# Causal attention with 64-row fp32r scores and a ring of three banks, and a feed-forward in pieces of 128 columns

### What does this kernel compute?

```python
# x: (2, 2048, 256); local layers: 8 heads of 64, window 128, HID = 682; causal: 16 heads of 16, latent 64
def causal(x):
    c_q, c_kv = x @ W_dq, x @ W_dkv                      # 256 -> 64 each
    Q, K, V = c_q @ W_uq, c_kv @ W_uk, c_kv @ W_uv       # 64 -> 16 heads x 16
    s = einsum('bqhd,bkhd->bhqk', Q, K) / 4, causal mask, softmax over 2048 keys
    return (attn @ V) @ W_o

def layer(x):
    ...                                                  # local attention
    h = layernorm(shift_token(x)) @ w1 + b1
    a, g = split(h, 2)                                   # 682 columns each
    return x + (a * gelu(g)) @ w2 + b2

x = x + 0.5 * two_layers(layernorm(x))
x = x + causal(layernorm(x))
x = x + 0.5 * two_layers(layernorm(x))
```

### What does the change do?

In the causal stage queries and keys come from TensorE already transposed: the latent (`CT`, now all 2048 tokens of a batch) is multiplied by the weights, repeated three times for each head (`WQ`). ScalarE evicts the result and GpSimd makes an fp32r high part and, with a factor of -1 or 0 for each row, the low part, so that 64 rows of fp32r hold high, low, high (16 rows each) and 2 rows for the maximum in two parts. Two heads lie in one tile, in rows 0 to 63 and 64 to 127, and their score products are issued one behind the other. Chunks are pairs of heads, and chunks, projections, values, maxima and outputs share a ring of three banks (4, 5, 6); the VectorE splitting, placing and the TensorE transposes of the parts are gone. The plan has new costs and places. In the feed-forward the 682 columns are one piece of 42 and five of 128; the small piece has both halves in one product (rows 0 to 41 and 64 to 105) and two products instead of three in the second matmul, whose last piece is issued for both output halves at the end.

```diff
-PIECE = [HID // NC + (c < HID % NC) for c in range(NC)]
-PIECE_AT = [sum(PIECE[:c]) for c in range(NC)]
-W1C = PIECE_AT[-1] + HID + P
+FULL = P * (NC - 1)
+TAIL = HID - FULL
+PIECE = [TAIL] + [P] * (NC - 1)
+PIECE_AT = [FULL] + [P * c for c in range(NC - 1)]
+TG = 64
+W1C = 2 * FULL + P
...
-TERMS = 6
-NSTG = 8
-KS = TERMS * CD
-MROWS = 3 * HG
+KS = 48
+KR = 64
...
+    parts = np.zeros((P, P))
+    for h in (0, KR):
+        parts[h + 2 * CD:h + 3 * CD, 0] = -1.0
+        parts[h + KS:h + KS + 2, 0] = -1.0
+        parts[h + CD:h + 2 * CD, 1] = -1.0
+        parts[h + KS:h + KS + 2, 2] = 1.0
...
-        PROJECT_AT = ((0, 1), (6, 7), (11, 12), (18, 19))
-        TURN_AT = ((3, 4, 5, 5), (9, 9, 10, 11), (14, 15, 16, 17), (21, 22, 23, 24))
-        FIRST_PROJECT_AT = ((0, 0), (2, 2), (5, 5), (9, 10))
-        FIRST_TURN_AT = ((1, 1, 1, 1), (3, 3, 4, 4), (7, 7, 8, 8), (12, 13, 14, 15))
+        PROD_AT = ((0, 1), (4, 6), (9, 11), (17, 19))
+        VALS_AT = (2, 13)
+        FIRST_PROD_AT = ((0, 0), (2, 2), (5, 5), (9, 9))
+        FIRST_VALS_AT = (1, 8)
...
+        RING = (4, 5, 6)
+        PV = 7
+        BANKS_OF = dict(chunk=2, prod=2, vals=1, maxima=1, flip=1, norm=1, out=1)
+        BY_ACT = ("prod", "vals", "maxima")
...
-                    for s in (1, 0):
-                        a = s * HID + PIECE_AT[c]
+                    for s in (1, 0) if c else (0,):
+                        a = s * FULL + PIECE_AT[c] if c else 2 * FULL
...
-                    for ch in range(KD):
-                        if not first:
+                    for c, ch in [(c, ch) for cs in (range(NC - 1), (NC - 1,)) for ch in range(KD) for c in cs]:
+                        z = PIECE[c]
+                        if c == 0 and not first:
                             pe.wait_ge(y_added, W(2, n - 1, ch + 1))
-                        for c in range(NC):
-                            z = PIECE[c]
-                            if ch == 0:
-                                pe.wait_ge(ag_low, W(NC, n, c + 1))
+                        if ch == 0:
+                            pe.wait_ge(ag_low, W(NC, n, c + 1))
+                        cs = slice(ch * P, (ch + 1) * P)
+                        if c == 0:
+                            mm(banks[:, 6 + ch, :], w2_hi[0:TG + z, c, cs], AG_hi[0:TG + z, c, :], start=True, stop=False)
+                            mm(banks[:, 6 + ch, :], w2_lo[0:z, c, cs], AG_hi[0:z, c, :], start=False, stop=False)
+                        else:
                             for i, (w, h) in enumerate(((w2_hi, AG_hi), (w2_hi, AG_lo), (w2_lo, AG_hi))):
-                                last = mm(banks[:, 6 + ch, :], w[0:z, c, ch * P:(ch + 1) * P], h[0:z, c, :],
-                                          start=(c == 0 and i == 0), stop=(c == NC - 1 and i == 2))
-                        last.then_inc(w2_ready, 1)
+                                last = mm(banks[:, 6 + ch, :], w[:, c, cs], h[:, c - (h is AG_lo), :], start=False,
+                                          stop=(c == NC - 1 and i == 2))
+                        if c == NC - 1:
+                            last.then_inc(w2_ready, 1)
...
+                def take_ring(kind, v, it):
+                    at = USES[kind].index((it, 0))
+                    last = [USES[kind][j - len(RING)] for j in range(at, at + BANKS_OF[it[0]]) if j >= len(RING)]
+                    if at < len(RING) and kind != PROLOGUE:
+                        pe.wait_ge(ring_dve, before_slot(N_DVE, kind, v))
+                        pe.wait_ge(ring_act, before_slot(N_ACT, kind, v))
+                    by_dve = [x for x in last if x[0][0] not in BY_ACT]
+                    by_act = [x for x in last if x[0][0] in BY_ACT]
+                    if by_dve:
+                        wait_alone(pe, ring_dve, freed_by_dve(kind, v, *by_dve[-1]))
+                    if by_act:
+                        wait_alone(pe, ring_act, freed_by_act(kind, v, by_act[-1][0]))
...
-                    if what == "project":
-                        _, m, hf = it
-                        i = turn(kind, v, it)
-                        pe.wait_ge(c_ct, v * 4 + m + 1)
-                        take_shared(i)
-                        for r in range(2):
-                            last = mm(shared[:, r * 192:(r + 1) * 192], CT[:, (2 * hf + r) * P:(2 * hf + r + 1) * P],
-                                      WB[:, ds((v % NG) * 192, 192)], start=True, stop=True)
-                        last.then_inc(shared_full, 1)
-                    elif what == "turn":
-                        _, m, s, hh = it
-                        i = turn(kind, v, it)
-                        if s == hh == 0:
-                            pe.wait_ge(c_placed, v * 28 + (7 * m + 7))
-                        take_shared(i)
+                    if what == "prod":
+                        _, m, pair = it
+                        if m == pair == 0:
+                            wait_alone(pe, c_ct, v + 1)
+                        take_ring(kind, v, it)
+                        for s in range(2):
+                            rows = slice(DC * s, DC * s + DC)
+                            last = mm(banks[:, ring_bank(kind, it, s), :], WQ[par][rows, pair * P:(pair + 1) * P], CT[rows, m * BLK:(m + 1) * BLK],
+                                      start=True, stop=True)
+                        last.then_inc(ring_full, 1)
+                    elif what == "vals":
+                        half = it[1]
+                        take_ring(kind, v, it)
+                        bank = banks[:, ring_bank(kind, it), :]
+                        for t in range(8):
+                            last = mm(bank[:, t * HG * CD:(t + 1) * HG * CD], CT[DC:P, (8 * half + t) * P:(8 * half + t + 1) * P],
+                                      WQ[par][DC:P, 2 * P:2 * P + HG * CD], start=True, stop=True)
+                        last.then_inc(ring_full, 1)
+                    elif what == "chunk":
+                        _, i, qb, r, kc, pair = it
+                        w = BLK if kc < qb else (r + 1) * P
+                        if (r, kc) == (0, 0):
+                            wait_alone(pe, c_split, v * 8 + (2 * qb + pair + 1))
+                        take_ring(kind, v, it)
                         for h in range(2):
-                            for r in range(4):
-                                last = nc.tensor.transpose(shared16[0:KS, h * BLK + r * P:h * BLK + (r + 1) * P],
-                                                           STG[:, s, r * HG + 2 * hh + h, 0:KS], identb)
-                        last.then_inc(shared_full, 1)
-                    elif what == "chunk":
-                        _, i, qb, r, kc, h = it
-                        w = BLK if kc < qb else (r + 1) * P
-                        bank = banks[:, 4 + i % 2, :]
-                        if (r, kc, h) == (0, 0, 0):
-                            pe.wait_ge(shared_kept, turn(kind, v, ("turn", qb, 1, 1)) + 1)
-                        if kind != PROLOGUE or i >= 2:
-                            pe.wait_ge(s1_max, v * 160 + (i - 1))
-                        last = mm(bank[:, 0:w], QT[par][0:KS, h, (4 * qb + r) * P:(4 * qb + r + 1) * P],
-                                  KTc[par][0:KS, h, kc * BLK:kc * BLK + w], start=True, stop=(kc < qb))
+                            rows = slice(KR * h, KR * h + KR)
+                            last = mm(banks[:, ring_bank(kind, it, h), 0:w], QT[par][pair][rows, (4 * qb + r) * P:(4 * qb + r + 1) * P],
+                                      KTc[par][pair][rows, kc * BLK:kc * BLK + w], start=True, stop=(kc < qb))
                         if kc == qb:
-                            last = mm(bank[:, r * P:(r + 1) * P], identb, causal_qb, start=False, stop=True)
-                        last.then_inc(s1_ready, 1)
+                            for h in range(2):
+                                last = mm(banks[:, ring_bank(kind, it, h), r * P:(r + 1) * P], identb, causal_qb, start=False, stop=True)
+                        last.then_inc(ring_full, 1)
...
-                        hd = 2 * hp + h
-                        bank = banks[:, hd, :]
-                        diag = kt >= 4 * qb
-                        last = mm(bank[:, 0:w], KTc[par][0:KS + MROWS, hd, kt * P:(kt + 1) * P],
-                                  QT[par][0:KS + MROWS, hd, qb * BLK + j * P:(qb + 1) * BLK], start=True, stop=not diag)
-                        if diag:
-                            last = mm(bank[:, 0:P], identb, causal_kb, start=False, stop=True)
+                        rows = slice(KR * h, KR * h + KR)
+                        last = mm(banks[:, 2 * hp + h, 0:w], KTc[par][hp][rows, kt * P:(kt + 1) * P],
+                                  QT[par][hp][rows, qb * BLK + j * P:(qb + 1) * BLK], start=True, stop=not diag)
+                    if diag:
+                        for h in range(2):
+                            last = mm(banks[:, 2 * hp + h, 0:P], identb, causal_kb, start=False, stop=True)
```

(143 more changed lines are left out.)

281 lines of the change are left out of this document (130 added, 151 removed).

### What did one profiled run look like?

The page is one execution under the profiler, slowest core; times in us unless marked ns, Lnnn a source line. Parts: engine busy times, 40 slices in busy tenths (PEclk is TensorE's granted clock), DMA queues, the critical chain, the costliest instruction groups (busy, mean ns, idle before and its releaser), DMA issues. The chain is left out here.

```text
span 4700.9 us, 82733 instructions
## 1 busy us (share of the span) xinstructions
PE 4045.9 (86%) x26976; PEld 2826.4 (60%) x26976; DVE 3018.4 (64%) x6604; ACT 2315.9 (49%) x4677; POOL 1255.1 (27%) x1019
## 2 busy tenths in 40 slices
PE   5999899899989668888888888887999897999897
PEld 4888677688867433333333333336888676888676
DVE  3888644788744466775765766716888445888544
ACT  2666533566633114455455454554666433666432
POOL 2666300566500100000000000005666003666200
PEclk8999899899999858999999999998999998999998
DMA  3000100000000100000000000010000100000002
GB/s 126 1 0 0 43 0 6 8 0 0 0 6 0 39 2 2 2 3 3 3 3 3 3 3 3 2 74 13 0 0 0 44 0 13 1 0 0 7 0 72
DMA packets 39182, 56.80 MB, mean 12 GB/s; under 512 B 16904, under 2 KB 31920, under 8 KB 38192
## 3 DMA queue, kind: packets, MB, share of 16 engines
q1 hardware_dynamic: 38960, 53.99, 3.3%
HBM read 39.81 MB, written 12.59 MB: 11 GB/s over the span
## 5 line engine op out<-in xcount | busy, mean ns | idle before, releaser
L648 PE MATMUL banks<-arena 128*32 128x512 f32 (+14 forms) x5504 | 1127.5, 465 | 178.2 <-DVE arena L1597 109.5
L1597 DVE TENSOR_REDUCE arena<-banks 128x1 f32<-128x512 f32 (+3 forms) x1280 | 721.4, 606 | 205.1 <-PE banks L648 190.6
L648 PEld LDWEIGHTS banks<-arena 128*32 128x32 f32 (+3 forms) x5504 | 351.5, 111 | 826.4 <-DVE arena L1597 470.2
L1270 ACT ACTIVATE arena<-banks 128x1024 f32<-128x1024 f32 (+3 forms) x640 | 561.0, 895 | 470.1 <-PE banks L648 465.5
L1139 ACT ACTIVATE local_space<-local_space 128x256 f32<-128x256 f32 x1024 | 506.1, 496 | 399.1 <-DVE local_space L1420 399.1
L648 PE MATMUL banks<-local_space 64*128 64x256 f32 (+1 forms) x6144 | 505.6, 316 | 3.5 <-DVE local_space L1391 3.5
L1710 POOL TENSOR_TENSOR local_space<-local_space 128x1024 f32<-128x1024 f32 x128 | 301.5, 2356 | 626.2 <-DVE local_space L1368 626.2
L648 PEld LDWEIGHTS banks<-local_space 64*128 64x128 f32 (+1 forms) x6144 | 413.4, 155 | 65.3 <-issue 47.4
L1712 POOL TENSOR_TENSOR local_space<-local_space,half_neg 128x16 f32<-128x16 f32 x128 | 374.4, 2925 | 23.1 <-DVE local_space L1401 23.1
L1476 DVE SCALAR_TENSOR_TENSOR mlp_space<-banks,layer_space,mlp_space 114x512 f32<-114x512 f32 (+1 forms) x192 | 144.2, 751 | 361.9 <-PE banks L648 205.8
L1779 POOL COPY arena<-XA 128x512 f32 (+1 forms) x32 | 34.4, 1075 | 1271.1 <-DVE arena L1576 1249.5
(11 more groups left out here) (143 smaller groups left out, 7399.6 us busy)
## 6 DMA issues: line engine op xcount, KB each, us to landing
resid<-XB SPq DMA_DIRECT2D x2, 4098.0 KB, 12.4
layer_space<-in_tables SPq DMA_DIRECT2D x4, 2048.0 KB, 15.9
layer_space<-in_L_ffn_wqkv SPq DMA_DIRECT2D x4, 1536.0 KB, 13.9
XB<-resid SPq DMA_DIRECT2D x12, 512.0 KB, 7.3
layer_space<-in_L_ffn_w SPq DMA_DIRECT2D x4, 1364.0 KB
arena<-in_L_attn_x SPq DMA_DIRECT2D x8, 512.0 KB, 4.9
out<-arena SPq DMA_DIRECT2D x8, 512.0 KB, 3.0
XB<-resid SPq DMA_DIRECT2D x4, 513.0 KB, 5.7
```

The source lines that it names most:

```text
L648: return nc.tensor.matmul(*a, **k)
L1270: nc.scalar.activation(PR[:, t % 2, 2 * hp:2 * hp + 2, 0:w], banks[:, 2 * hp:2 * hp + 2, 0:w], ACT.Exp, scale=CSCALE).then_inc(e_done, 1)
L1597: nc.vector.reduce_max(MXP[:, r * HG + h, kc:kc + 1], banks[:, 4 + i % 2, 0:w], AX.X).then_inc(s1_max, 1)
```

### How long did it take before?

| | |
|---|---|
| median of 3 runs | 4700.57 us (4700.11 to 4701.63) |
| profiled execution, own time | 4702.72 us |
| its span | 4700.9 us |
| mean granted TensorE clock | 0.949 of full speed |
| PE busy | 4045.9 us (86%) |
| DVE busy | 3018.4 us (64%) |
| ACT busy | 2315.9 us (49%) |
| POOL busy | 1255.1 us (27%) |

### What was expected?

TensorE was taken to bound the feed-forward, no single engine the causal slots, VectorE the prologue. Savings of 59 (feed-forward), 217 (seven slots) and 25 us (prologue and last slot) sum to 301 us, giving 4400 us; range 4280 to 4540 us.

### Did it help?

The edit hardly moved the run time (+0.48%).

The change made the kernel slightly slower: a median of 4723.52 us in 5 runs (4714.58 to 4726.75) beside 4700.57 us. The ratio to before is 1.0048, with a 95% interval of 1.0033 to 1.0063.

The account below looks back on a forecast made before the run.

Parts of the forecast that it names:

- Feed-forward: 8 products of 0.23 us less in each of 32 blocks, 59 us: In the TensorE-bound feed-forward, products per block fall from 72 up and 36 down to 66 and 34, saving 59 us.
- VectorE's work falls by 17 us per slot, to about 101 us: In the causal stage, splitting and placing leave VectorE, about 4 us per block, taking its floor from about 118 to 101 us.
- The slot comes down to 145 us: In the causal stage, a slot falls from 176 to 145 us; seven slots save 31 us each, 217 us.
- Row halves halve 60 us of score products per slot: In the causal stage, TensorE's score products become overlapping pairs in two row halves, which halves some 60 us per slot.
- The prologue is bound by VectorE and gains: Ahead of the causal slots, VectorE is busy 17.0 of 20 us; prologue and last slot together save about 25 us.
- The way to the other side: In the causal slots, clock falls to 0.50 and row halves gain nothing: slots grow some 40 us, total about 4950; slower 0.07.
- a time within 2% of before: For the whole kernel, the outcome that its time stays the same, given a chance of 0.02.

### Why was the prediction wrong?

The forecast was 4400 us, 6% faster; the kernel took 4723.5 us, 0.5% slower. The main cause is that the new causal stage loses about 102 us, while the new feed-forward alone gains 80 us (4627.3 us with only that part). That stage is eight slots, one for each unit, and a prologue. Against the kernel before, seven slots grew by 11.2 us each and the prologue by 29 us. The causal stage loses the time in two ways, and either remedy alone more than cancels the 23 us net loss (gains here are taken from ratios to the kernel before on the same chip, each good to about 10 us, and not from the times as they stand):

- **The ring's grain.** A chunk was a pair of heads in two of three banks, and VectorE was told of both at once. TensorE could start the next pair only when the first maximum of this pair had ended. In a stretch at the full clock its products started 0.30 us after that end and were ready for VectorE 0.54 us later, while the second maximum lasted only 0.60 us, so VectorE stood for 0.24 us. With chunks of one head in the same ring the kernel took 4641.2 us, 82 us less: the slots fell from 189.2 to 181.4 us and the prologue from 267.6 to 234.3 us. A part of the slots' gain may be the clock's, which rose to 0.87 with it; in the prologue the clock hardly moved (0.61 to 0.65).
- **The granted clock.** TensorE's clock in the slots fell from 0.97 to 0.82 of full speed; a pair of products took 0.57 us at the lower level and 0.31 us at the higher. With idle products added in its waits, and nothing taken away, the clock was 0.95, the slots 181.8 us and the kernel 4658.5 us, 74 us less.

These two were not tried together, and their gains need not add. Even if they did, a slot would come to 174 us, 4 less than before and 29 above the forecast. So they account for the kernel having become slower, and not for all of what the forecast missed; what holds a slot near 175 us stays open. A lesser third: a projection held two of the three banks while ScalarE evicted it. With its products and the values' in fp32r instead of fp32, and three tiles moved for it, the kernel took 4689.9 us, 34 us less.

Point by point:

- *Feed-forward: 8 products of 0.23 us less in each of 32 blocks, 59 us.* Nearly right for the products: the blocks follow at 28.14 instead of 29.79 us, and the four feed-forwards are together 52 us shorter from their first product to their last. The other 26 of the 80 us were not in the sum: TensorE waited 11.3 to 13.9 us ahead of each feed-forward, behind a ScalarE that waited for the load of the output weights, and waits 5.7 us now. So most of the excess is a wait that nobody had priced.
- *VectorE's work falls by 17 us per slot, to about 101 us.* Nearly right: it fell by 13.2 us, from 117.1 to 103.9 us.
- *The slot comes down to 145 us "with fewer turns of waiting".* This is the step that failed; the slot came to 189.2 us. It took idle time to shrink along with the work, and priced a slot by VectorE's floor, with no term for TensorE's time at the clock that it would get. Instead VectorE's idle time rose from 61 to 85 us per slot, and TensorE's busy time from 148 to 159 us, with fewer products, while its idle time stayed at 30. VectorE's amount of work was not the bound: 261 us more of it cost only 69 us. The number of TensorE's products was not either: with the transposed scores multiplied twice the kernel took 18 us less, but at a clock of 0.92 instead of 0.82. With chunks of one head TensorE was idle for only 13 of 181.4 us, at a clock of 0.87, and VectorE for 78. That a slot is a chain of handoffs through banks, in which TensorE's products count with their full time, fits all of these runs; none shows it alone.
- *Row halves halve 60 us of score products per slot.* The halves overlap, but a pair needs 0.31 us where two products over all rows, 0.23 us apart in the feed-forward, need 0.46 us, at the full clock: a third less, not half. The forecast read the halving from 64-row products whose durations add up to far more than their 505.6 us; but durations of products over all rows overlap as well (0.39 us long, 0.23 us apart), so that row could not tell it. In sum by form, the two kinds of score products fell from about 98 to 83 us of busy time per slot, and the fp32 projection and its values brought 15 us of their own.
- *The prologue is bound by VectorE and gains.* It lost 29 us though its VectorE work fell by 17 us. It had been read as bound by VectorE from 17.0 busy us in 20, but the same row has TensorE busy for 17.0 us as well, at a clock of 0.50, and over the whole prologue VectorE was busy for 140 of 238.7 us. VectorE's idle time there went from 98 us to 144, and with chunks of one head to 111.
- *The way to the other side was named: the clock falls with thinner TensorE work and row halves gain nothing, 4950 us, with a chance of 0.07.* The clock did fall, to 0.82 and not to 0.50, and row halves gained something, so a slot grew by 11 us and not by 40. The chance was low for a prologue that already ran at 0.65, and a time within 2% of before, which is what came, had been given 0.02. What drew the clock down was not separated: TensorE is busy by the profile for 84% of a slot where it was 83% before.

### What carries over to other kernels?

Count what two engines exchange through PSUM in hand-overs, not in work: before a ring gets coarser items, compare the time from a bank's release to the next item being full with the work that the consumer still has then. When no engine is busy all the time, taking work away from one need not give anything: here a slot had 13 us less of VectorE's work and was 11 us longer. On TensorE other products can also come with another clock; read the granted clock of the stretch, and price the change at both levels. An idle product in a wait is a cheap way to find out whether the clock is what is missing.

### What did the runs show of the hardware that was not expected?

More TensorE work made the kernel faster twice: an idle product of 384 columns ahead of nearly each of 640 chunk pairs (three behind a projection) took 74 us off, and 1120 further score products in seven slots took 35 us off those. In both the granted clock rose, from 0.82 to 0.95 and 0.92. Shorter work went the other way with the clock: with fp32r projections it fell from 0.82 to 0.79. At the full clock two fp32r products of 512 columns in row halves hold TensorE for 0.31 us until the next group starts, against 0.23 us for one such product over all rows in the feed-forward: 1.5 times its rate, not twice.
